# Graph attention with residual and layer norm: the low half of x made on GpSimd, the bias of v added at v's copy

**Profile.** The page is one execution under the profiler, slowest core; times in us unless marked ns, Lnnn a source line. Parts: engine busy times, 40 slices in busy tenths (PEclk is TensorE's granted clock), DMA queues, the critical chain, the costliest instruction groups (busy, mean ns, idle before and its releaser), DMA issues.

```text
span 634.2 us, 18239 instructions
## 1 busy us (share of the span) xinstructions
PE 583.5 (92%) x6336; PEld 525.1 (83%) x6336; DVE 549.5 (87%) x809; ACT 467.8 (74%) x1868; POOL 176.7 (28%) x233
## 2 busy tenths in 40 slices
PE   5899999999999999999999999999999999999983
PEld 5788888889888889888889888889888889888962
DVE  4878898998898998898998898998898998898884
ACT  4587778777778777778777778777778777778772
POOL 1103233133233133233133233133233133233233
PEclk9999999999999999999999999999999999999985
DMA  7300222210222210222210222210222220211101
GB/s 245 117 18 18 84 84 83 83 62 21 83 83 83 83 58 24 83 83 83 83 59 23 83 83 83 83 59 24 83 83 83 83 63 20 83 58 51 52 26 50
DMA packets 32415, 44.18 MB, mean 70 GB/s; under 512 B 2320, under 2 KB 28304, under 8 KB 32400
## 3 DMA queue, kind: packets, MB, share of 16 engines
q1 hardware_dynamic: 32304, 43.98, 21.7%
q0 software_dynamic: 96, 0.00, 0.0%
HBM read 31.40 MB, written 12.58 MB: 69 GB/s over the span
## 4 chain that ended last, share of the span: by engine, by line
PE 51%; DVE 31%; issue 13%; ACT 2%; DMA 1%; DVEq 1%; SPq 0%; POOL 0%; POOLq 0%
PE ps_proj L293 17%; PE ps_proj L290 11%; PE ps_score L251 8%; DVE logits L469 8%; DVE neg_max L476 8%; PE ps_attT L269 6%; PE ps_score L229 6%; DVE xT_hi L446 6%; DVE probsT L485 3%; PE ps_att L240 3%; DVE normed L518 2%; DVE mask_pos L455 1%; DVE inv_sum L498 1%; ACT probs L350 1%; DMA w_raw<-in_wk 1%
## 5 line engine op out<-in xcount | busy, mean ns | idle before, releaser
L350 ACT ACTIVATE probs<-logits,neg_max 128x128 f32<-128x128 f32 x768 | 298.9, 393 | 0.1
L290 PE MATMUL ps_proj<-xT_hi,w_hi 128*128 128x256 f32 x576 | 173.6, 301 | 6.5 <-DVE w_lo L438 5.8
L290 PE MATMUL ps_proj<-xT_hi,w_lo 128*128 128x256 f32 x576 | 162.6, 282 | 0.0
L290 PE MATMUL ps_proj<-xT_lo,w_hi 128*128 128x256 f32 x576 | 162.5, 282 | 0.0
L350 ACT ACTIVATION_READ_ACCUMULATOR probs<-logits,neg_max 128x1 f32 x768 | 146.7, 191 | 0.0
L251 PE MATMUL ps_score<-ident,probs 128*128 128x128 f32 x768 | 97.4, 277 | 33.0 <-DVE logits L469 30.6
L469 DVE TENSOR_TENSOR logits<-ps_score,mask 128x1536 f32<-128x1536 f32 x64 | 112.3, 1754 | 8.3 <-PE ps_score L229 7.8
L476 DVE TENSOR_REDUCE neg_max<-logits 128x6 f32<-128x768 f32 x128 | 119.0, 931 | 0.0
L290 PEld LDWEIGHTS ps_proj<-xT_hi,w_hi 128*128 128x128 f32 x576 | 109.2, 190 | 10.8 <-DVE xT_lo L448 5.7
L251 PEld LDWEIGHTS ps_score<-ident,probs 128*128 128x128 f32 x768 | 84.7, 141 | 39.7 <-issue 34.2
L595 POOL TENSOR_TENSOR var_eps<-mean_var,eps 128x1 f32<-128x1 f32 x64 | 12.1, 190 | 354.0 <-DVE mean_var L544 354.0
(11 more groups left out here) (36 smaller groups left out, 763.6 us busy)
## 6 DMA issues: line engine op xcount, KB each, us to landing
xT_raw<-in_xT SPq DMA_DIRECT2D x32, 384.0 KB, 3.7
x_nat<-in_x SPq DMA_DIRECT2D x32, 384.0 KB, 3.4
out<-normed SPq DMA_DIRECT2D x32, 384.0 KB, 2.7
adj_raw<-in_adj SPq DMA_DIRECT2D x32, 128.0 KB, 3.2
w_raw<-in_wq SPq DMA_DIRECT2D x3, 192.0 KB, 3.7
w_raw<-in_wk SPq DMA_DIRECT2D x3, 192.0 KB, 6.3
w_raw<-in_wv SPq DMA_DIRECT2D x3, 192.0 KB, 6.4
bv_row<-in_bv SPq DMA_DIRECT2D x1, 192.0 KB, 5.6
```

Of the source, the lines that this page charges most:

```text
L290: mm = pe.matmul(ps_proj[:, u % 2, 0:W2], w_half[:, u // C, c, m * P:(m + 1) * P], x_half[par][:, c, :], start=(n == 0), stop=(n == 3 * C ...
L350: e = act.activation(probs[t][:, j, c, :], logits[t][:, j, c, :], ACT.Exp, bias=neg_max[t][:, i:i + 1], accum_out=row_sum[(2 * par + s - b ...
```

**Starting point.**

- Time, median of 3 runs: 636.31 us (634.92 to 637.10)
- Span of the profiled execution: 634.2 us (of that execution only the span is recorded)
- TensorE matmuls busy: 583.5 us, 92%
- VectorE busy: 549.5 us, 87%
- ScalarE busy: 467.8 us, 74%
- GpSimd busy: 176.7 us, 28%
- Chain that ended last: TensorE 51%, VectorE 31%, issue 13%
- Low half of x on VectorE: 32 passes, 980 ns each
- Bias pass on GpSimd: 32 passes, 1834 ns each
- Residual on GpSimd: 64 passes, 1109 ns each

**Computes.**

```python
def layer(x, adj, Wq, bq, Wk, bk, Wv, bv, beta):
    q, k, v = (split_heads(x @ W + b) for W, b in ((Wq, bq), (Wk, bk), (Wv, bv)))
    scores = einsum('bhqd,bhkd->bhqk', q, k) / sqrt(32) + beta * adj[:, None]
    scores = where(adj[:, None] > 0, scores, -9e15)
    out = merge_heads(einsum('bhqk,bhkd->bhqd', softmax(scores), v))
    return layernorm(x + out)
```

**Modification.** The subtraction that makes the low half of x moves for all pairs from the third on from VectorE to GpSimd, behind the residual of the slot s = 1; the first two pairs keep it on VectorE. VectorE adds the bias of v where it moves v from PSUM to SBUF. The pass over x that added the bias, its two buffers and its semaphore are removed: the residual reads x as loaded, and the load of x waits for the residual that last read the buffer.

```diff
@@ -89,7 +89,6 @@
         inv_sum = sb("inv_sum", [P, J, C])
         attended = sb("attended", [P, D])
         x_nat = [sb(f"x_nat{i}", [P, 2, D]) for i in range(2)]
-        x_bv = [sb(f"x_bv{i}", [P, 2, D]) for i in range(2)]
         y = [sb(f"y{i}", [P, D]) for i in range(2)]
         stats = sb("stats", [P, 6])
         mean_var = [sb(f"mean_var{i}", [P, 2]) for i in range(2)]
@@ -122,7 +121,6 @@
         xT_ready = sem("xT_ready")
         mneg_ready = sem("mneg_ready")
         mask_ready = sem("mask_ready")
-        xbv_ready = sem("xbv_ready")
 
         proj_done = sem("proj_done")
         qk_copied = sem("qk_copied")
@@ -176,7 +174,7 @@
             def pair(p, par):
                 if pair_exists(p):
                     if not isinstance(p, int) or p >= 2:
-                        sp.wait_ge(xbv_ready, p - 1)
+                        sp.wait_ge(y_ready, 2 * p - 2)
                     load_x(p, par)
                 if pair_exists(p + 2):
                     sp.wait_ge(mask_ready, p + 1)
@@ -444,6 +442,9 @@
                 if not isinstance(p, int) or p >= 2:
                     dve.wait_ge(proj_done, 8 * p - 8)
                 dve.tensor_copy(xT_hi[par][:], xT_raw[par][:]).then_inc(xhi_ready, 1)
+
+            def first_xT_lo(p, par):
+
                 dve.wait_ge(xhi_ready, p + 1)
                 dve.tensor_tensor(xT_lo[par][:], xT_raw[par][:], xT_hi[par][:], ALU.subtract)\
                     .then_inc(xT_ready, 1)
@@ -489,7 +490,7 @@
                 dve.wait_ge(proj_done, 8 * p + 7 + g)
                 if not isinstance(p, int) or p >= 2:
                     dve.wait_ge(attT_done, 2 * p - 2)
-                dve.tensor_copy(v[par][:, g, :], ps_proj[:, g, 0:D]).then_inc(v_copied, 1)
+                dve.tensor_tensor(v[par][:, g, :], ps_proj[:, g, 0:D], bv_row[:], ALU.add).then_inc(v_copied, 1)
 
             def scale_attended(p, par, s):
 
@@ -550,12 +551,15 @@
                     make_mask(p + 1, 1 - par, quad + 1 + par)
 
             split_x(0, 0, 1)
+            first_xT_lo(0, 0)
             split_w(0)
             split_w(1)
             dve.wait_ge(const_loaded, 16 * 3)
             make_mask(0, 0, 1)
             split_x(1, 1, 1)
+            first_xT_lo(1, 1)
             split_w(2)
+            dve.wait_ge(bv_loaded, 16)
             for p in range(2):
                 for s in range(2):
                     slot(p, p % 2, s, p // 2)
@@ -569,22 +573,20 @@
 
         @block.gpsimd
         def _(pool):
-            def add_bv(p, par, n):
-
-                pool.wait_ge(x_loaded[par], 16 * n)
-                if not isinstance(p, int) or p >= 2:
-                    pool.wait_ge(y_ready, 2 * p - 2)
-                pool.tensor_tensor(x_bv[par][:], x_nat[par][:], bv_row[:].unsqueeze(1).broadcast_to([P, 2, D]),
-                                   ALU.add).then_inc(xbv_ready, 1)
-
-            def residual(p, par, s):
+            def make_xT_lo(p, par):
+
+                pool.wait_ge(xhi_ready, p + 1)
+                pool.tensor_tensor(xT_lo[par][:], xT_raw[par][:], xT_hi[par][:], ALU.subtract)\
+                    .then_inc(xT_ready, 1)
+
+            def residual(p, par, s, quad):
 
                 n = 2 * p + s - 2
                 pool.wait_ge(att_scaled, n)
-                pool.wait_ge(xbv_ready, p if s else p - 1)
+                pool.wait_ge(x_loaded[1 - par if s else par], 16 * (quad + par if s else quad))
                 if graph_exists(p, s, 5):
                     pool.wait_ge(normed_ready, n - 2)
-                x_of = x_bv[1 - par] if s else x_bv[par]
+                x_of = x_nat[1 - par] if s else x_nat[par]
                 pool.tensor_tensor(y[1 - s][:], attended[:], x_of[:, 1 - s, :], ALU.add).then_inc(y_ready, 1)
 
             def make_rstd(p, s):
@@ -599,10 +601,11 @@
                 pool.tensor_tensor(rstd[t][:], var_eps[:], power[:], ALU.pow).then_inc(rstd_ready, 1)
 
             def slot(p, par, s, quad):
-                if s == 0 and pair_exists(p - 1) and (not isinstance(p, int) or p >= 1):
-                    add_bv(p - 1, 1 - par, quad + par)
-                if graph_exists(p, s, 3):
-                    residual(p, par, s)
+                if graph_exists(p, s, 3):
+                    residual(p, par, s, quad)
+                if s == 1 and pair_exists(p + 2):
+                    make_xT_lo(p + 2, par)
+                if graph_exists(p, s, 3):
                     make_rstd(p, s)
 
             pool.dma_start(bq_col[:], bq).then_inc(const_loaded, 16)
@@ -611,7 +614,6 @@
             pool.memset(eps[:], EPS)
             pool.memset(power[:], -0.5).then_inc(power_ready, 1)
             pool.wait_ge(power_ready, 1)
-            pool.wait_ge(bv_loaded, 16)
             for p in range(2):
                 for s in range(2):
                     slot(p, p % 2, s, p // 2)
```

**Effect.** New time over old: 0.956, so faster.

The changed kernel takes 608.09 us (median of 4 runs, 607.0 to 608.42) against 636.19 us before (median of 4, 634.92 to 637.1). The ratio is 0.956, with a 95% interval of 0.9543 to 0.9577: 28.1 us faster. The profiled execution took 608.42 us, with a span of 606.3 us.

The account below looks back on a forecast made before the run. TensorE was taken to bound the kernel but for its wait for VectorE's logits pass, 30.6 us in 30 pairs. 30 x 0.88 = 26 us off 636.3 gives 610 us, range 604 to 623.

Parts of the forecast that it names:

- The path: Odd slot: what leaves VectorE's gapless chain ahead of the logits brings TensorE's transposes forward; 30.6 us waited in 30 times.
- The size: Odd slot: logits pass starts at 311.09 instead of 311.97 us, 0.88 us earlier; 30 times, 26 us gained.
- the 0.15 us of waiting that were forecast to remain: TensorE in the odd slot: about 1.0 us waited, 0.88 us removed, about 0.15 us left.
- The even slot: VectorE's normalization falls from 1.35 to about 0.47 us without x_bv, buying nothing: the copy of v already waits for TensorE.
- The addition in place of the copy of v: VectorE's copy out of PSUM becomes an addition, 0.56 us for the same 384 elements as "attended": no price.
- The estimate for GpSimd: GpSimd loses x_bv (1.84 us) and gets a 768-element subtraction, about 1.8 us, read by TensorE a slot later.
- The way to the other side: Odd slot: GpSimd's subtraction holds up the logits pass by 1.84 us, starting it 0.96 us later: 665 us; slower, chance 0.04.
- The ground given: Against the logits being held up: "attended", which also reads PSUM, kept its 0.56 us beside x_bv.

**Why the prediction was right.**

The cause of the gain is one wait. The kernel works on graphs in pairs, one slot for each graph of a pair. In the odd slot, that of the second graph, VectorE ran the normalization of an older graph, the cast of x (its rounded high half), the subtraction for the low half of x and the logits pass without a gap, and TensorE, with nothing else left to do, waited 1.03 us for the logits before it could write the transposes over the scores. With the subtraction gone from ahead of the logits, that wait fell from 30.6 us to 1.4 us over the span, and the time from 636.19 to 608.09 us. That it was the place of the subtraction is shown twice: with the subtraction alone moved to GpSimd, without the bias part, the kernel took 607.01 us, and with it kept on VectorE but put last in the odd slot, 607.15 us. That nothing else of the change mattered is shown by the bias part alone (the bias added at the copy of v, the subtraction in its old place): 635.59 us, a ratio of 0.9992 (0.9979 to 1.0005).

The cast in the kernel before, behind which the subtraction began at 311.09 us and the logits pass at 311.97 us:

```profile
309.70 1.36 DVE L446 CAST xT_hi<-xT_raw 128x768 fp32r<-128x768 f32 x1
```

The points one by one:

- *The path.* Foretold was that what leaves the chain of the odd slot brings the transposes forward until TensorE waits no more. Right, and it holds in the other direction too: with a useless pass of half the size put in the old place of the subtraction, the wait was 15.8 us again and the kernel took 619.98 us.
- *The size.* 26 us were forecast, 28.1 measured. The term that was too small is what a pair gains: 0.88 us were taken, from the start of the low half to the start of the logits, and 0.99 us came. The start of the logits was set equal to the start of the subtraction it replaces. But the subtraction reads what the cast has just written and waits for it: it began at 311.09 us, 311.09 - (309.70 + 1.36) = 0.03 us after the cast had ended. The logits need nothing of the cast and began, in the changed kernel, 299.76 - 299.68 = 0.08 us before its end. These 0.11 us a pair, 3.3 us in 30 pairs, are the difference in that term, and so most of the 0.15 us of waiting that were forecast to remain went as well: 0.04 us are left. Longer waits for the weights at the start took 1.3 us back.
- *The even slot.* In the slot of the first graph the normalization fell from 1.35 to 0.47 us as forecast, and bought nothing, as forecast: VectorE waits 39.2 us for the projection of v in place of 12.6.
- *The addition in place of the copy of v.* No price was forecast, and there is none: 549 ns a pass after, 550 before.
- *The estimate for GpSimd.* About 1.8 us were forecast for the subtraction there; it is 1853 ns a pass. VectorE took 980 ns for the same. The Trainium skill says in "GPSIMD Engine Reference", section 4.1, Engine selection, that an elementwise operation with two inputs is about twice as slow on GpSimd and belongs on VectorE. The trace agrees on the ratio (1.89). The slower pass cost nothing here (607.01 us with the subtraction alone moved to GpSimd, 607.15 us with it kept on VectorE in a late place): its result is read a slot later.
- *The way to the other side.* The rival was that the subtraction on GpSimd would hold up the logits. It did not: the logits pass takes 1751 ns on average, 1754 before. The changed kernel alone does not test it well, since the logits pass starts first there, at 299.68 us, and the subtraction 0.16 us later. The kernel with the useless half pass does: the subtraction on GpSimd starts 0.31 us ahead of the logits (305.64 and 305.95 us), and the logits pass takes 1.74 us all the same, 1751 ns on average. The ground given, that a pass which reads PSUM kept its length beside a GpSimd pass, carried over.

**What to carry to other kernels.**

Where one engine waits for another once a period, first find the passes that run without a gap ahead of the release, and ask of each whether the released work needs it. Here the transposes did not need one pass of 0.96 us, the subtraction for the low half of x, and taking it out gained 28 us in 30 pairs. Moving it later on the same engine, into a stretch where that engine waits anyway, did as much as moving it to another engine. Count the gain from the start of the successor relative to the pass before it, not from the removed pass alone, and only up to the wait that is there: 0.99 of 1.03 us here, after which TensorE is the limit and half a pass more in the same place cost 12 us.

**What was not expected of the hardware.**

The cast of x, which stands ahead of the logits in VectorE's order, is itself held up. In the changed kernel its shortest pass takes 549 ns and its median pass 1359 ns (in the kernel before, 549 and 1360); the first three, at 3.88, 15.85 and 28.21 us, take 0.55 to 0.56 us, and GpSimd has no pass beside them. All instructions of its line, changed kernel (ns: minimum, median, maximum; first and last start in us):

```profile
L444 DVE CAST xT_hi<-xT_raw x32: 549/1359/1366, 3.9 to 550.8; 128x768 fp32r<-128x768 f32 x32
```

In the odd slot the cast starts at 298.40 us, 0.06 us after the residual on GpSimd, which runs to 299.34; it ends 0.42 us later than that, as if it had stood nearly until then. The fourth cast of the changed kernel starts 0.16 us ahead of the residual instead; it keeps its 0.55 us, and it is the residual that is longer, 1.24 us in place of about 1.0 to 1.1:

```profile
45.96 0.55 DVE L444 CAST xT_hi<-xT_raw 128x768 fp32r<-128x768 f32 x1
```

```profile
46.12 1.24 POOL L590 TENSOR_TENSOR y<-attended,x_nat 128x384 f32<-128x384 f32 x1 [15.37 <-DVE attended L504]
```

The normalization of the even slot (the slot of the first graph of a pair) showed the same as the later casts beside the GpSimd pass that the change removed: 1.35 us with it and 0.47 without. A useless subtraction of 384 elements, put on VectorE behind the cast in one more kernel, has two inputs from SBUF. The one time that it started behind the residual, at 46.03 us, it took 1.35 us. In the odd slots after that it started 0.16 us ahead of the subtraction on GpSimd and took 0.55 us, and the GpSimd pass took longer, 2.10 us in place of 1.85:

```profile
305.64 2.10 POOL L581 TENSOR_TENSOR xT_lo<-xT_raw,xT_hi 128x768 fp32r<-128x768 f32 x1 [0.49 <-DVE xT_hi L445]
```

The Trainium skill describes this in "SBUF — State Buffer", section "SBUF: two separate sides": a port pair of SBUF is shared by the two engines as an exclusive lock, taken for a whole instruction by whichever starts first, and VectorE needs it for its two-port modes and, against a GpSimd pass that reads SBUF, for passes with two inputs from SBUF. The lengths above agree with it in who is held up, and so do the logits, with one input from PSUM, which kept theirs (1751 ns). That the cast and the normalization run in such a mode no run here shows. That the cast would take about 0.55 us in every odd slot without the residual ahead of it was not tried in any run.
